# Layer 2 of a two-layer graph kernel: target rows loaded by halves, product and reduction in place of fused sums, one-hots compared on VectorE, turned back on TensorE and weighted on ScalarE

## The chip, the cores and the metric

The kernel runs on one core of a Trainium2 chip. The metric is the device time of one execution in microseconds. Before the change the median of 3 runs is 3197.01 us (3196.95 to 3200.81).

## What is computed

There are 6,250 nodes of 128 features and 206,250 edges, sorted by their target. Two layers follow each other, and after each the result is added to its input and normalised. The change touches the second layer alone (E edges, `src` and `dst` their ends):

```python
proj = feat @ fc_weight.T
el = proj[src]
er = proj[dst]
e = jnp.sum(jax.nn.leaky_relu(el + er, 0.2) * attn, axis=-1)
gate = jax.nn.sigmoid(jnp.sum(el * er, axis=-1))
w = jax.nn.sigmoid(e * gate)
neigh_sum = jax.ops.segment_sum(feat[src] * w[:, None], dst, num_segments=N)
neigh = neigh_sum / jnp.maximum(deg, 1.0)[:, None]
rst = (1.0 + eps[0]) * feat + neigh
```

## The kernel before, in words

The edges lie in 58 groups of 3,584, and each group covers one or more windows of 128 target nodes. A *body* is one group against one window; here there are 58 of them. A body has 7 steps (`NS`), a step 4 columns (`STEP`) of 128 edges, so a step handles 512 edges, with one edge of each column on each partition. Every engine runs the same loop over the bodies with the 7 steps written out, and all order between engines is by semaphores written by hand. Buffers have one slot for each of the 7 steps and come round once a body.

What a step does, in order of its data:

- **GpSimd** (line 1454) gathers, with four indirect DMAs, the rows `[proj, feat]` of the sources of 4 x 128 edges into `got`, 128 KB each. It waits for the step's indices and for the sum that frees the slot (`summed`, the step seven before).
- **The target one-hot**, turned so that partitions are nodes and columns are edges: ScalarE's `match` (lines 1561 and 1564) takes the absolute distance between each edge's target and the partition's node and then `relu(1 - distance)`, six steps ahead (`TURN`). The targets come by SP as 512 numbers in f32, the same on all partitions (`dst_b`, line 1386).
- **TensorE's `expand`** (line 1616), five steps ahead (`EXPAND`): 12 bf16 matmuls of the one-hot with the window's projection, which is kept as three bf16 parts, give `er` in PSUM.
- **VectorE** (lines 1522 to 1545): four fused product-sums of `el` and `er` give `q`; `larger` (line 1475) ends the leaky relu of the step before; an addition writes `el + er` over `er` in PSUM; `score` (line 1480), for the step before, is four fused product-sums with `attn`; `weigh` (line 1466), for two steps before, is four comparisons of the node numbers 0 to 127 with each edge's target, multiplied with `w`, and gives the weighted one-hot with partitions as edges; `gated` (line 1487) multiplies score and gate.
- **ScalarE** also takes the sigmoids (lines 1569 and 1595) and the leak 0.2 x (line 1597).
- **TensorE's `sum_rows`** (line 1623), two steps late (`LATE`), multiplies the gathered features with the weighted one-hot into `sum_ps`, in f32. In step 2 it leaves this out; in step 3 it waits for `add_body` (line 1492), VectorE's addition of the finished body into `sums`, and sums two steps.

SP issues, in one order in each body: the window's first node, three small loads for VectorE's `dl`, and then for each step the targets and the indices of the next body, once the present body has used them, with the two halves of the window's projection between (line 1394). Before the loop it loads 7 pairs of indices and targets, stores the 13 blocks of the projection's parts to HBM (line 1405), and then loads the first window. At the end of the loop each engine runs what the delays left over. After it the sums are turned, scaled and normalised, and stored.

The targets' flat row in HBM (`dst_row`) is written ahead of the layer, from a turned copy in PSUM (lines 1229 to 1307).

Of the kernel before, what the change touches and what calls it, by code (L numbers as in the profile page):

```python
# [21 lines left out]
I32 = mybir.dt.int32  # L22
ALU = mybir.AluOpType
# [4 lines left out]
P = 128  # L28
# [5 lines left out]
EXPAND = 5  # L34
TURN = 6
# [20 lines left out]
def graph_layers(nc, x, src, dst, edge_type, W_msg, b_msg, edge_embed, W_ih, W_hh, b_ih, b_hh,  # L56
# [41 lines left out]
    dst_row = nc.dram_tensor("dst_row", [1, NBT * P * P], F32).ap()  # L98
# [5 lines left out]
    with ExitStack() as whole:  # L104
# [1087 lines left out]
        with ExitStack() as ph:  # L1192
# [3 lines left out]
            d_row = sums[:, 0:NBT * P].rearrange("p (b e) -> p b e", e=P)  # L1196
# [131 lines left out]
        with ExitStack() as ph:  # L1328
# [4 lines left out]
            dst_b = work[:, 0:NS * STEP * P].rearrange("p (c e) -> p c e", c=NS)  # L1333
            apart1 = sb("apart1", [P, STEP * P], BF16, ph)
            idx1 = sb("idx1", [P, NS, STEP], I32, ph)
            win = sb("win", [P, 2, 3, D], BF16, ph)
            dl_in = sb("dl_in", [P, GROUP], F32, ph)
            first_dl = sb("first_dl", [P, 1], F32, ph)
            first_t = sb("first_t", [P, 1], F32, ph)
            at_now = sb("at_now1", [P, 1], I32, ph)  # L1340
            less = sb("less", [P, 1], F32, ph)
            pos = sb("pos", [P, 1], F32, ph)
            one1 = sb("one1", [P, 1], F32, ph)
# [9 lines left out]
            idx_in = [sem(f"idx_in1_{c}") for c in range(NS)]  # L1353
            gathered = [sem(f"gathered1_{c}") for c in range(NS)]
            dst_in = [sem(f"dst_in1_{c}") for c in range(NS)]
# [3 lines left out]
            less_done = sem("less_done")  # L1359
            apart_done = sem("apart_done1")  # L1360
            hot_done = sem("hot_done1")
            er_done = sem("er_done")
            q_done = sem("q_done")
            gate_done = sem("gate_done")
# [6 lines left out]
            dl_done = sem("dl_done1")  # L1371
# [5 lines left out]
            LATE = 2  # L1377

            with nc.Block() as block:
                @block.sync  # L1380
                def _(sp):
# [8 lines left out]
                    def load_idx(c, col):  # L1390
                        sp.dma_start(idx1[:, c, :], src_rows[:, bass.ds(col + c * STEP, STEP)]).then_inc(idx_in[c], 16)
# [20 lines left out]
                    with every_body(sp) as k:  # L1412
                        sp.wait_ge(less_done, k + 1)
                        sp.sem_inc(body_begun, 1)
                        load_first(k + 1)
                        col = column(sp, k)
                        sp.wait_ge(dl_done, k + 1)
                        sp.sem_inc(body_begun, 1)
                        sp.dma_start(dl_in[:], dst_rows[:, bass.ds(col, GROUP)]).then_inc(body_in, 16)
                        sp.dma_start(first_dl[:], first_row[:, bass.ds(k, 1)].to_broadcast([P, 1])).then_inc(body_in, 16)  # L1420
# [3 lines left out]
                        for c in range(NS):  # L1424
                            if c in (0, HALF + 1):
                                sp.wait_ge(er_done, NS * k + (HALF if c == 0 else NS) + 1)
                                sp.sem_inc(body_begun, 1)
                                load_window(c > 0, at_next)
                            sp.wait_ge(apart_done, NS * k + c + 1)
                            sp.sem_inc(body_begun, 1)  # L1430
# [9 lines left out]
                    for c in range(NS):  # L1440
                        sp.wait_ge(dst_in[c], bodies * 16 + 16)
                        sp.wait_ge(idx_in[c], bodies * 16 + 16)
# [111 lines left out]
                def _(act):  # L1554
# [36 lines left out]
                    with every_body(act) as k:  # L1591
                        for c in range(NS):
# [6 lines left out]
                            if c == 1:  # L1599
                                offset(k + 1)  # L1600
# [174 lines left out]
```

## Time and profile before

| | before |
|---|---|
| median of 3 runs | 3197.01 us |
| the profiled execution | 3197.61 us |
| its span | 3195.5 us |
| busy: PE, DVE, ACT, POOL | 67%, 78%, 51%, 67% of the span |
| mean granted TensorE clock | 0.768 of full speed |
| layer 2's loop | from about 1,075 to 3,156 us of the span |

Times are microseconds, unless ns is said. PE is TensorE, DVE VectorE, ACT ScalarE, POOL GpSimd, SP the engine that issues most DMAs. A row of instructions has the line of the kernel, the engine, the operation, what is written and read, its form and count; then the busy time and the mean of one in ns, then the idle time of the engine in front of them with what ended it ("issue" is idle time in which the engine waited for nothing that the profile shows). In a timeline the first two numbers are the start and the length.

### The profile page before, as it was taken

Reading aid. Unit: us, or ns where it says so; the run is one execution under the profiler, and the core shown is the slowest. Engines: PE = TensorE matmul, PEld = TensorE weight load, DVE = VectorE, ACT = ScalarE, POOL = GpSimd, SP = SyncE. Lnnn points to the kernel's source line nnn. Section 1 sums busy time; section 2 is a strip of 40 time slices with the busy share of each in tenths; the row PEclk is TensorE's granted clock in tenths of the full one; section 3 lists DMA queues with packets and bytes.
Section 4 is the critical chain, followed back from the end, with each engine's and each line's share of the span. In section 5 each row is a group of like instructions: output and inputs, shape, how many; then the busy total and the mean of one; then the engine's idle time right before and its main releaser. Section 6 shows DMA issues by size and latency. Waiting matters only on the chain. (4 is left out here: it accounts for less than half of the span.)

```text
span 3195.5 us, 64915 instructions
## 1 busy us (share of the span) xinstructions
PE 2132.5 (67%) x13842; PEld 1728.3 (54%) x13842; DVE 2493.8 (78%) x12793; ACT 1623.8 (51%) x3531; POOL 2141.0 (67%) x2223
## 2 busy tenths in 40 slices
PE   1899999999988455556555555555555555555554
PEld 1577777777744445555554554444554545454543
DVE  6777777777736688888888887888888878888887
ACT  2565565555633454544544554445444544444455
POOL 3576766776710277777777777777777777777772
PEclk9999999999998776666666666667667666666665
DMA  8222222222210665555555555555655566556653
GB/s 148 85 72 70 73 69 69 72 69 70 71 54 27 204 173 159 159 168 163 160 162 166 163 157 165 165 162 157 168 162 162 157 168 164 159 159 168 163 159 102
DMA packets 357885, 425.07 MB, mean 133 GB/s; under 512 B 174163, under 2 KB 242141, under 8 KB 357740
## 3 DMA queue, kind: packets, MB, share of 16 engines
q0 software_dynamic: 103728, 266.13, 30.3%
q1 hardware_dynamic: 251800, 156.64, 18.7%
q8 instruction: 63, 1.03, 0.1%
q10 hardware_dynamic: 2212, 0.60, 0.1%
q14 instruction: 82, 0.67, 0.1%
HBM read 399.44 MB, written 23.70 MB: 132 GB/s over the span
## 5 line engine op out<-in xcount | busy, mean ns | idle before, releaser
L1454 POOL DMA_INDIRECT got<-rows,idx x1624 | 1551.7, 955 | 548.6 <-issue 506.9
L1623 PE MATMUL sum_ps<-whot,got 128*128 128x128 f32 x3264 | 689.7, 381 | 637.9 <-DVE whot L1466 567.7
L1623 PEld LDWEIGHTS sum_ps<-whot,got 128*128 128x128 f32 x3264 | 594.5, 273 | 725.7 <-DVE whot L1466 635.5
L1616 PE MATMUL er_ps<-win,hot_t 128*128 128x128 bf16 x4932 | 532.2, 287 | 280.3 <-ACT hot_t L1564 242.9
L768 POOL DMA_INDIRECT got<-x_rows,idx x532 | 545.0, 1025 | 245.9 <-issue 156.6
L1522 DVE CUSTOM_DVE_ANT_0 small_rows<-got,er_ps 128x128 f32<-128x128 f32 x1624 | 370.2, 284 | 383.0 <-DMA got<-rows,idx 356.8
L1616 PEld LDWEIGHTS er_ps<-win,hot_t 128*128 128x128 bf16 x4932 | 473.5, 135 | 321.8 <-ACT hot_t L1564 271.9
L923 ACT CAST work<-c_ps 128x318 bf16<-128x318 f32 x1092 | 456.1, 431 | 336.3 <-PE c_ps L999 327.5
L950 PE MATMUL span_ps<-x_parts,work 128*126 128x393 bf16 x2756 | 609.9, 331 | 0.0
L1466 DVE TENSOR_SCALAR whot<-iota_f,dl,w_s 128x128 f32<-128x128 f32 x1632 | 460.0, 359 | 4.0 <-ACT w_s L1569 4.0
L1597 ACT ACTIVATE small_rows<-er_ps 128x512 f32<-128x512 f32 x406 | 242.5, 597 | 377.6 <-DVE er_ps L1534 375.5
L950 PEld LDWEIGHTS span_ps<-x_parts,work 128*126 128x126 bf16 x2756 | 371.2, 135 | 94.5 <-issue 2.4
L1480 DVE CUSTOM_DVE_ANT_0 small_rows<-small_rows,a_all 128x128 f32<-128x128 f32 x1628 | 378.7, 288 | 0.0
L1561 ACT ACTIVATE apart<-work,less 128x512 bf16<-128x512 f32 x406 | 289.7, 714 | 166.0 <-DMA work<-dst_row 165.9
L865 DVE TENSOR_SCALAR right<-codes_f,now 128x318 bf16<-128x318 f16 x1092 | 363.0, 339 | 0.0
L999 PE MATMUL c_ps<-right,left 128*128 128x318 bf16 x1092 | 320.3, 301 | 62.4 <-DVE right L865 61.9
L1564 ACT ACTIVATE hot_t<-apart,one 128x512 bf16<-128x512 bf16 x406 | 293.0, 722 | 36.0
L1595 ACT ACTIVATE gate_s<-q_s 128x4 f32<-128x4 f32 x406 | 83.2, 205 | 427.7 <-DVE q_s L1522 415.2
L1534 DVE TENSOR_TENSOR er_ps<-got,er_ps 128x512 f32<-128x512 f32 x406 | 280.7, 691 | 0.0
L1475 DVE TENSOR_TENSOR small_rows<-small_rows,er_ps 128x512 f32<-128x512 f32 x407 | 277.7, 682 | 0.0
L863 DVE TENSOR_SCALAR left<-iota_h,now 128x119 bf16<-128x119 f16 x1092 | 267.0, 245 | 3.8 <-DVE hot L810 2.5
L999 PEld LDWEIGHTS c_ps<-right,left 128*128 128x128 bf16 x1092 | 105.9, 97 | 131.7 <-DVE right L865 61.4
(240 smaller groups left out, 1848.9 us busy)
## 6 DMA issues: line engine op xcount, KB each, us to landing
work<-dst_row SPq DMA_DIRECT2D x413, 256.0 KB, 3.9
got<-rows,idx POOLq DMA_INDIRECT x1624
win<-parts SPq DMA_DIRECT2D x118, 96.0 KB
got<-x_rows,idx POOLq DMA_INDIRECT x532
idx<-src_rows SPq DMA_DIRECT2D x413, 2.0 KB, 3.6
parts<-split SPq DMA_DIRECT2D x13, 384.0 KB, 7.0
x_rows<-x_parts SPq DMA_DIRECT2D x2, 2320.5 KB
rows<-nodes SPq DMA_DIRECT2D x13, 256.0 KB, 2.6
```

Source lines behind the costliest of these rows:

```text
L768: pool.indirect_dma_start(got[:, c, i, 0:3 * D], None, x_rows, bass.IndirectOffsetOnAxis(ap=idx[:, c, i:i + 1], axis=0)).then_inc(gathered ...
L865: dve.tensor_scalar(right[:, s, :], codes_f[:], now[:, h, 1, t:t + 1], None, ALU.is_equal).then_inc(made, 1)
L923: act.copy(cols_sb[:, h, :, t * W:(t + 1) * W], c_ps[:, (CG * h + t) % CB, 0:HW].rearrange("p (h d) -> p h d", d=W)).then_inc(c_copied, 1)
L950: mm = pe.matmul(span_ps[0:ROWS, h, 0:PW], cols_sb[:, h, b, :], x_parts[:, b, 0:PW], start=(b == 0), stop=(b == HI - 1))
L999: pe.matmul(c_ps[:, (CG * h + t) % CB, 0:HW], left[:, s, :], right[:, s, :], start=True, stop=True).then_inc(counted, 1)
L1454: pool.indirect_dma_start(got[:, c, i, :], None, rows, bass.IndirectOffsetOnAxis(ap=idx1[:, c, i:i + 1], axis=0)).then_inc(gathered[c], 16)
L1466: m = dve.tensor_scalar(whot[:, c, i, :], iota_f[:], dl[:, at:at + 1], w_s[:, c, i:i + 1], ALU.is_equal, ALU.mult)
L1480: mm = dve.tensor_tensor_reduce(l_s[:, i, :], l_s[:, i, :], a_all[:], 1.0, 0.0, ALU.mult, ALU.add, e_s[:, c, i:i + 1])
L1522: mm = dve.tensor_tensor_reduce(pr_s[:, i, :], el[:, i, :], er[:, i, :], 1.0, 0.0, ALU.mult, ALU.add, q_s[:, c, i:i + 1])
L1564: act.activation(hot_t[:, c, :], apart1[:], ACT.Relu, scale=-1.0, bias=one1[:]).then_inc(hot_done, 1)
L1616: mm = pe.matmul(er_ps[:, c, i * D:(i + 1) * D], hot_t[:, c, i * P:(i + 1) * P], win[:, int(c >= HALF), part, :], start=(part == 0), stop= ...
L1623: mm = pe.matmul(sum_ps[:, 0:P], got[:, c, i, D:2 * D], whot[:, c, i, :], start=(c == 0 and i == 0), stop=(c == NS - 1 and i == STEP - 1))
```

## The change

- SP loads targets and indices in two halves of a body, steps 0 to 2 and 3 to 6, each behind the landing of the last gathers of that half, in the order indices, targets, window. The targets are 16-bit integers. The three loads for `dl` are gone; the first node is still loaded.
- GpSimd waits for indices twice a body in place of seven times.
- `q` and the score are each one product of 512 and one `tensor_reduce` over the last axis, which waits for the product.
- The turned one-hot is one comparison of 512 on VectorE, five steps ahead; the node numbers are one small addition a body.
- Once `larger` has read a step's `er`, TensorE turns the one-hot back into its place in PSUM, with four matmuls with the identity; ScalarE copies it to `whot` with `w` as scale. `weigh` on VectorE and `match` on ScalarE are gone. `EXPAND` goes from 5 to 4.

The diff, cut to its core:

```diff
-EXPAND = 5
-TURN = 6
+EXPAND = 4
+TURN = 5
...
-    dst_row = nc.dram_tensor("dst_row", [1, NBT * P * P], F32).ap()
+    dst_row = nc.dram_tensor("dst_row", [1, NBT * P * P], I16).ap()
...
+            half_of = ((0, HALF), (HALF, NS - HALF))
...
-                    def load_dst(c, col):
-                        sp.dma_start(dst_b[:, c, :],
-                                     dst_row[:, bass.ds(col * P + c * STEP * P, STEP * P)].to_broadcast([P, STEP * P])
-                                     ).then_inc(dst_in[c], 16)
+                    def load_dst(h, col):
+                        c, m = half_of[h]
+                        sp.dma_start(dst_b[:, c:c + m, :],
+                                     dst_row[:, bass.ds(col * P + c * STEP * P, m * STEP * P)
+                                             ].to_broadcast([P, m * STEP * P])).then_inc(dst_in[h], 16)
...
-                    for c in range(NS):
-                        load_idx(c, col)
-                        load_dst(c, col)
+                    for h in range(2):
+                        load_idx(h, col)
+                        load_dst(h, col)
...
-                        for c in range(NS):
-                            if c in (0, HALF + 1):
-                                sp.wait_ge(er_done, NS * k + (HALF if c == 0 else NS) + 1)
-                                sp.sem_inc(body_begun, 1)
-                                load_window(c > 0, at_next)
-                            sp.wait_ge(apart_done, NS * k + c + 1)
-                            sp.sem_inc(body_begun, 1)
-                            load_dst(c, col_next)
+                        for h, c in ((0, HALF - 1), (1, NS - 1)):
                             sp.wait_ge(gathered[c], 16 * STEP * k + 16 * STEP)
                             sp.sem_inc(body_begun, 1)
-                            load_idx(c, col_next)
+                            load_idx(h, col_next)
+                            sp.wait_ge(hot_done, NS * k + c + 2)
+                            sp.sem_inc(body_begun, 1)
+                            load_dst(h, col_next)
+                            sp.wait_ge(er_done, NS * k + c + 2)
+                            sp.sem_inc(body_begun, 1)
+                            load_window(h, at_next)
...
-                    def weigh(c, n):
-
-                        dve.wait_ge(w_done, n + 3)
-                        for i in range(STEP):
-                            at = c * STEP + i
-                            m = dve.tensor_scalar(whot[:, c, i, :], iota_f[:], dl[:, at:at + 1], w_s[:, c, i:i + 1],
-                                                  ALU.is_equal, ALU.mult)
-                        m.then_inc(whot_done, 1)
+                    def match(c, k):
+
+                        m = NS * k + c
+                        dve.wait_ge(dst_in[int(c >= HALF)], 16 * k + 16)
+                        dve.wait_ge(node_done, k + 1)
+                        dve.wait_ge(turned_back, m - TURN + 1)
+                        dve.tensor_scalar(hot_t[:, c, :], dst_b[:, c, :], node_no[:], None, ALU.is_equal
+                                          ).then_inc(hot_done, 1)
...
-                        for i in range(STEP):
-                            mm = dve.tensor_tensor_reduce(l_s[:, i, :], l_s[:, i, :], a_all[:], 1.0, 0.0,
-                                                          ALU.mult, ALU.add, e_s[:, c, i:i + 1])
-                        mm.then_inc(e_done, 1)
+                        dve.tensor_tensor(l_s[:], l_s[:], a_all[:].unsqueeze(1).to_broadcast([P, STEP, D]), ALU.mult
+                                          ).then_inc(e_ready, 1)
+                        dve.wait_ge(e_ready, n + 2)
+                        dve.tensor_reduce(e_s[:, c, :], l_s[:], AX.X, ALU.add).then_inc(e_done, 1)
...
+                            dve.tensor_tensor(pr_s[:], el, er, ALU.mult).then_inc(q_ready, 1)
+                            dve.wait_ge(q_ready, n + 1)
+                            dve.tensor_reduce(q_s[:, c, :], pr_s[:], AX.X, ALU.add).then_inc(q_done, 1)
...
+                            match((c + TURN) % NS, k + (c + TURN) // NS)
                             score((c - 1) % NS, n - 1)
...
-                            dve.wait_ge(summed, n + 1)
-                            weigh((c - 2) % NS, n - 2)
                             gated((c - 1) % NS, n - 1)
...
+                    def weigh(c, n):
+
+                        act.wait_ge(turned_back, n + 3)
+                        act.wait_ge(w_done, n + 2)
+                        act.wait_ge(summed, n + 2)
+                        for i in range(STEP):
+                            m = act.activation(whot[:, c, i, :], er_ps[:, c, i * P:(i + 1) * P], ACT.Copy,
+                                               scale=w_s[:, c, i:i + 1])
+                        m.then_inc(whot_done, 1)
...
-                            match((c + TURN) % NS, k + (c + TURN) // NS)
                             weight((c - 1) % NS, n - 1)
+                            weigh((c - 1) % NS, n - 1)
...
+                    def turn_back(c, n):
+                        pe.wait_ge(l_done, n + 3)
+                        for i in range(STEP):
+                            mm = pe.matmul(er_ps[:, c, i * P:(i + 1) * P], hot_t[:, c, i * P:(i + 1) * P], ident_b[:],
+                                           start=True, stop=True)
+                        mm.then_inc(turned_back, 1)
...
-                            pe.wait_ge(l_done, n + 1)
+                            pe.wait_ge(whot_done, n + 1)
                             expand((c + EXPAND) % NS, k + (c + EXPAND) // NS)
...
+                            turn_back((c - 1) % NS, n - 1)
```

## Rows read from the trace of the kernel before

**Rows 1.** Stretches: busy us (instructions) of each engine, clock, DMA share, GB/s.

```profile
1200.00:3100.00 1900.00, 1080.62 (x7536) 960.10 (x7534) 1556.61 (x8774) 945.01 (x1992) 1440.51 (x1508) 0.66 0.59 162
```

**Rows 2.** Costliest groups, line 1454; then its ns min/median/max, first and last start.

```profile
L1454 POOL DMA_INDIRECT got<-rows,idx x1624 | 1551.7, 955 | 548.6 <-issue 506.9
...
L1454 POOL DMA_INDIRECT got<-rows,idx x1624: 943/949/1069, 1079.3 to 3141.0; - x181
```

**Rows 3.** Groups by form, VectorE, 1,200 to 3,100 us.

```profile
L1522 DVE CUSTOM_DVE_ANT_0 small_rows<-got,er_ps 128x128 f32<-128x128 f32 x1506 | 343.5, 284 | 343.4 <-DMA got<-rows,idx 341.0
```

**Rows 4.** Timeline of VectorE, the loop's first step and the next one's start.

```profile
1109.59 0.29 DVE L1522 CUSTOM_DVE_ANT_0 small_rows<-got,er_ps 128x128 f32<-128x128 f32 x1 [23.80 <-PE er_ps L1616]
...
1110.43 0.68 DVE L1475 TENSOR_TENSOR small_rows<-small_rows,er_ps 128x512 f32<-128x512 f32 x1
...
1111.62 0.28 DVE L1480 CUSTOM_DVE_ANT_0 small_rows<-small_rows,a_all 128x128 f32<-128x128 f32 x1
...
1112.47 1.11 DVE L1466 TENSOR_SCALAR whot<-iota_f,dl,w_s 128x128 f32<-128x128 f32 x4
1113.50 0.15 DVE L1487 TENSOR_TENSOR eg_s<-e_s,gate_s 128x4 f32<-128x4 f32 x1
1113.57 0.28 DVE L1522 CUSTOM_DVE_ANT_0 small_rows<-got,er_ps 128x128 f32<-128x128 f32 x1
```

**Rows 5.** Groups by form, VectorE, ahead of layer 2's loop.

```profile
L865 DVE TENSOR_SCALAR right<-codes_f,now 128x318 bf16<-128x318 f16 x1092 | 363.0, 339 | 0.0
...
L1167 DVE TENSOR_TENSOR d_s<-d_s,z_s 128x512 f32<-128x512 f32 x13 | 9.0, 692 | 0.5
...
L1245 DVE CAST split<-rest 128x512 bf16<-128x512 f32 x13 | 5.6, 427 | 0.4
...
L600 DVE TENSOR_REDUCE of_k<-work 128x23 f32<-128x1334 f32 x1 | 1.5, 1533 | 0.0
...
L532 DVE TENSOR_REDUCE least<-sums 126x1 f32<-126x1152 f32 x1 | 1.3, 1344 | 0.0
```

**Rows 6.** Timeline of ScalarE, the last stage.

```profile
3164.64 1.63 ACT L1687 ACTIVATE nodes<-nodes,offset_s,rstd 128x128 f32<-128x128 f32 x4
```

**Rows 7.** DMA issues, 1,200 to 3,100 us: count, KB each, median us to landing.

```profile
work<-dst_row SPq DMA_DIRECT2D x376, 256.0 KB, 3.9
...
first_t<-first_row SPq DMA_DIRECT2D x54, 0.5 KB, 2.6
```

**Rows 8.** Timeline, VectorE's and SP's answer to a step's landing.

```profile
2010.17 0.29 DVE L1522 CUSTOM_DVE_ANT_0 small_rows<-got,er_ps 128x128 f32<-128x128 f32 x1 [0.51 <-DMA got<-rows,idx]
...
2011.01 0.35 SPq L1386 DMA_DIRECT2D work<-dst_row  x1
```

**Rows 9.** Timeline, the loop's end: GpSimd, VectorE, TensorE.

```profile
3140.97 0.95 POOL L1454 DMA_INDIRECT got<-rows,idx  x1 [0.30 <-issue]
...
3145.05 0.29 DVE L1522 CUSTOM_DVE_ANT_0 small_rows<-got,er_ps 128x128 f32<-128x128 f32 x1 [0.94 <-DMA got<-rows,idx]
...
3151.77 3.78 PE L1623 MATMUL sum_ps<-whot,got 128*128 128x128 f32 x16 [1.51 <-DVE whot L1466]
...
3155.68 0.29 DVE L1492 TENSOR_TENSOR sums<-sums,sum_ps 128x128 f32 x1 [2.51 <-PE sum_ps L1623]
```

**Rows 10.** Timeline, the loop's start: SP and GpSimd.

```profile
1075.58 0.35 SPq L1383 DMA_DIRECT2D first_t<-first_row  x1
...
1083.70 15.93 SPq L1405 DMA_DIRECT2D parts<-split  x13
...
1116.47 0.95 POOL L1454 DMA_INDIRECT got<-rows,idx  x1 [12.34 <-PE sum_ps L1623]
...
1130.68 0.94 POOL L1454 DMA_INDIRECT got<-rows,idx  x1 [4.40 <-PE sum_ps L1623]
```

**Rows 11.** Stretches, as in rows 1.

```profile
1094.00:1099.00 5.00, 0.00 (x0) 0.00 (x0) 0.00 (x0) 4.86 (x8) 3.78 (x5) 0.50 1.08 381
```

**Rows 12.** Costliest groups, layer 0's gathers.

```profile
L768 POOL DMA_INDIRECT got<-x_rows,idx x532 | 545.0, 1025 | 245.9 <-issue 156.6
```

More of the change, by code:

```diff
@@ L22 @@
 I32 = mybir.dt.int32
+I16 = mybir.dt.int16
 ALU = mybir.AluOpType
@@ L1195, in graph_layers @@
             dst_f = sb("dst_f", [P, TILES], F32, ph)
-            d_row = sums[:, 0:NBT * P].rearrange("p (b e) -> p b e", e=P)
+            d_row = sums[:, 0:NBT * P // 2].bitcast(I16).rearrange("p (b e) -> p b e", e=P)
             both_ps = psum("both_ps", [P, NBT * P + NTL], F32, ph)
@@ L1352, in graph_layers @@
             sum_ps = psum("sum_ps1", [P, 512], F32, ph)
-            idx_in = [sem(f"idx_in1_{c}") for c in range(NS)]
+            idx_in = [sem(f"idx_in1_{h}") for h in range(2)]
             gathered = [sem(f"gathered1_{c}") for c in range(NS)]
-            dst_in = [sem(f"dst_in1_{c}") for c in range(NS)]
+            dst_in = [sem(f"dst_in1_{h}") for h in range(2)]
             first_in = sem("first_in")
@@ L1363, in graph_layers @@
             q_done = sem("q_done")
+            q_ready = sem("q_ready")
+            e_ready = sem("e_ready")
             gate_done = sem("gate_done")
@@ L1439, in _ @@
                         sp.wait_ge(win_in[h], bodies * 16 + 16)
-                    for c in range(NS):
-                        sp.wait_ge(dst_in[c], bodies * 16 + 16)
-                        sp.wait_ge(idx_in[c], bodies * 16 + 16)
+                    for h in range(2):
+                        sp.wait_ge(dst_in[h], bodies * 16 + 16)
+                        sp.wait_ge(idx_in[h], bodies * 16 + 16)
                     sp.sem_inc(body_begun, 1)
@@ L1501, in _ @@
                     dve.memset(er_ps[:, NS - 1, :], 0.0).then_inc(zeros_set, 1)
-                    dve.memset(one1[:], 1.0).then_inc(zeros_set, 1)
-                    dve.tensor_tensor_reduce(pr_s[:, 0, :], ident[:], iota_f[:], -1.0, 0.0,
+                    dve.memset(hot_t[:, NS - 1, :], 0.0).then_inc(zeros_set, 1)
+                    dve.tensor_tensor_reduce(pr_s[:, 0, :], ident[:], iota_f[:], 1.0, 0.0,
                                              ALU.mult, ALU.add, pos[:]).then_inc(zeros_set, 1)
-                    dve.memset(dl[:], -1.0).then_inc(dl_done, 1)
                     dve.wait_ge(zeros_set, 9)
-                    dve.wait_ge(dl_done, 1)
-                    dve.sem_inc(w_done, 1)
+                    dve.sem_inc(hot_done, 1)
+                    number(0)
+                    for c in range(TURN):
+                        dve.wait_ge(dst_in[int(c >= HALF)], 16)
+                        dve.wait_ge(node_done, 1)
+                        dve.tensor_scalar(hot_t[:, c, :], dst_b[:, c, :], node_no[:], None, ALU.is_equal
+                                          ).then_inc(hot_done, 1)
                     dve.sem_inc(leaked, 1)
@@ L1520, in _ @@
                             dve.wait_ge(er_done, n + 2)
[L1521 to L1524 removed]
+                            dve.tensor_tensor(pr_s[:], el, er, ALU.mult).then_inc(q_ready, 1)
+                            dve.wait_ge(q_ready, n + 1)
+                            dve.tensor_reduce(q_s[:, c, :], pr_s[:], AX.X, ALU.add).then_inc(q_done, 1)
                             larger((c - 1) % NS, n - 1)
                             if c == LATE:
[L1527 to L1528 removed]
+                                dve.wait_ge(body_in, 16 * k + 16)
                                 dve.sem_inc(body_begun, 1)
                                 dve.reg_mov(now, dve.value_load(at_now[0:1, 0:1], min_val=0, max_val=N - 1))
[L1531 to L1532 removed]
+                                number(k + 1)
                             dve.wait_ge(q_done, n + 1)
@@ L1547, in _ @@
                     score(NS - 1, last)
-                    weigh(NS - 2, last - 1)
                     gated(NS - 1, last)
-                    weigh(NS - 1, last)
                     add_body(dve.snap(before, min_val=0, max_val=N - 1), bodies)
@@ L1643, in _ @@
                                 sum_rows((c - LATE) % NS, n - LATE)
+                            turn_back((c - 1) % NS, n - 1)
                     bodies = pe.value_load(bodies_i[0:1, 0:1], min_val=1, max_val=MAXB)
+                    turn_back(NS - 1, bodies * NS - 1)
                     for c in range(NS - LATE, NS):
```

77 lines of the change are left out of this document (20 added, 57 removed).

## The prediction, made before the change was run

> **What bounds the kernel now.** I read the busy time by stretches first, then the groups of instructions, then the timeline. Layer 2 runs from about 1,080 to 3,156 us: 58 bodies of 7 steps, 406 steps. In its even middle [rows 1] VectorE looks like the bound, with 1,557 of 1,900 us busy (82%) against 76% for GpSimd. But GpSimd's busy time leaves out the issue between two gathers: 1,900 us hold 1,508 gathers, one every 1.260 us, and the group [rows 2] has a median of 0.949 us for one, and behind nearly all of them an idle bit put down to "issue", some 0.30 us. So GpSimd has no slack: 4 gathers make a step of 5.04 us, 28 a body of 35.3 us. The check is VectorE's side: its first instruction of a step waits 341 us for gathers that have not landed [rows 3], and nothing else holds VectorE for long. Where it does not wait, a step takes it 3.98 us (from 1109.59 to 1113.57 [rows 4]). The reader is to see that the engine with the highest share has 1 us in 5 to spare and the one below it has none.
>
> **VectorE, per step.** From the same rows [rows 4]: the four narrow product-sums of q take 0.84 us, the maximum and the sum 1.19 together, the four of the score 0.85, the four weightings 1.03, the gated product 0.07. The change makes of each set of four a product of 512 and a reduction of 512 that waits for it. A 512-wide product in a chain of dependent ones costs 0.692 + 0.5/13 = 0.73 [rows 5]. The reductions of 1,152 and 1,334 elements took 1.344 and 1.533, so 1.04 ns for an element, and 512 take 0.68; instructions that don't wait for each other overlap by some 0.08, so 0.59 for q's (the maximum follows, independent) and 0.72 for the score's (the gated product waits for it). So q goes from 0.84 to 1.32, the score from 0.85 to 1.45: the wide form is dearer. The weightings leave (1.03). The comparison with 16-bit numbers comes in: no row has this type. The nearest in size and output is the cast of 512 to bf16, 0.427, which I take, 0.35 with the overlap; the ends are 0.339 (a 16-bit comparison of 318) and 0.692 (a full-rate 512). A step: 1.32 + 1.19 + 0.35 + 1.45 + 0.07 = 4.38 us, 0.40 more than before and still 0.66 under GpSimd's 5.04. At the dear end it is 4.64. **VectorE gets slower and it costs nothing in the middle**; its cover is the wait of rows 3, and above 5.04 us a step each further 0.1 us would cost 41 us.
>
> **ScalarE and TensorE.** ScalarE was busy 945/377 = 2.5 us a step [rows 1]. It loses two 512-wide activations and gets four scaled copies of 128, which took 1.63 for four elsewhere [rows 6]; even with nothing taken off, 4.1 is below 5.04. The weighting stands behind the sigmoid and ahead of the next gate and leak, which nobody needs before VectorE's next step. TensorE adds four bf16 matmuls to 1,081/377 = 2.9 us; the twelve of an expansion are part of that, so this is well under 1 us. Turning back waits for the maximum of the same step, and the next expansion and sums queue behind it; ScalarE's weighting waits for it, and VectorE's comparison only two steps later. All of it lies beside the gathers.
>
> **SP, and the new wait.** A body's DMA issues go from 20 to 8. GpSimd's own waits get fewer, which is worth nothing: its idle bit is as long within a step as between two. What matters is when the target rows come. Their second half (steps 3 to 6, 512 KB) is asked for only when step 6's gathers have landed, behind the index load: 0.84 us after that landing, if idx and dst follow as now [rows 8]. It lands after some 5.2 us: 256 KB take 3.9, next to nothing takes 2.6 [rows 7], so 1.3 more for the next 256 KB; the ends are 3.9 (bytes free) and 7.8 (all bytes). VectorE asks for it in step 5, in the comparison for step 3 of the next body. So in every body VectorE stands in step 5 until 6.0 us after step 6's gathers have landed, with its score, gated product and step 6 queued behind. Does GpSimd feel it? It may refill the first buffer of a body only after that buffer's rows of the body before are summed, which TensorE does in step 3 after VectorE's addition of the body. From the landing of step 6: 6.0, rest of step 5 1.87 (0.35 + 0.73 + 0.72 + 0.07), four steps 17.5, the small node number at most 0.15, step 3 up to the addition 0.73 + 0.59 + 1.19 + 0.29 = 2.80, half of sixteen matmuls 1.9 [rows 9]: 30.3 us. GpSimd comes there 29 gathers after the last one of that step 6, which started 4.1 us before its landing [rows 9]: 36.5 - 4.1 = 32.5 us. Slack 2.2 us: the lag is made good within the body, and the middle stays at GpSimd's pace. **Change in the middle: 0.**
>
> **The start.** GpSimd stands still twice, 12.34 and 4.40 us [rows 10], because five steps of buffers are full and TensorE waits for windows, which wait for 13 stores of the projection's parts. SP issues 15 loads ahead of these, 8.12 us; now 5, so the stores start up to 10 x 0.54 = 5.4 us sooner. The DMA engines are full then, at 381 GB/s [rows 11]; 0.9 MB fewer is 2.4 us at least. I take 3.5. The second stop comes from the next body's rows being asked for late in a slow first round; with half 0 asked for as soon as step 2's gathers are there, I take 3 of the 4.1 us beyond the usual bit. Together -6.5; ends -2.4 and -9.5.
>
> **The end.** The last body also waits for target rows, of a body that never comes. Before, step 6's landing to the last addition takes 3155.97 - 3145.05 = 10.9 us [rows 9]. After: 6.0 + 1.87 + step 6 4.38 + maximum, score and gated product 2.2 + sigmoid and weighting 1.63 + last sum 1.9 + 0.3 = 18.3. **+7.4**; ends +5 and +11 (landing).
>
> **The gathers' own length.** Mean 955 against median 949 ns [rows 2]: 6 ns x 1,624 = 10 us is lost to something that stretches single ones, 6 ns for each of the weightings, which leave. In layer 0 the mean is 1,025 [rows 12] beside twice the 1,092 sixteen-bit comparisons of the layer [rows 5] (line 863 has one for each of line 865): 76 x 532 / 2,184 = 18 ns for each. The 406 new ones so cost 2.4 to 7.5 us; I take 6, near layer 0's, as those are the 16-bit ones. Net -4; ends -10 and +12 (layer 0's loss by comparison width, doubled and more).
>
> **Sum.** The profiled execution took 3197.6 us (span 3195.5 and 2.1 around it), 0.6 above the median of the runs. 3197.6 - 6.5 - 4 + 7.4 = 3194.5, so 3194 against the median. About 0.2%, 6.4 us, can be told from no change: the forecast is **no change to speak of**, with its own range 3184 to 3207.
>
> **Rivals.**
> (a) Port. Stretched gathers are rows 2's mean above the median, and if they come from the time that VectorE's comparing instructions hold something GpSimd needs, then four of 0.36 us a step become one of 0.43, and 10 us become 3: -7 instead of -4, and with a start at its better half 3188. For it: the surplus is small where few 16-bit comparisons run. Against: layer 0's 18 ns each. The Trainium skill has this as a rule (SBUF — State Buffer, Who interferes with whom): a VectorE instruction in a two-port mode, tensor_scalar among them, shuts GpSimd out of the port pair that they share for its whole length, while ScalarE has ports of its own; the trace agrees that there is a loss, and bounds it at 10 us here.
> (b) Starved GpSimd, the other side. If the half load takes its dear end (7.8) and the comparison runs at full rate (five of them, 0.26 dearer each), the chain above grows by 2.6 + 1.3 to 34.2, 1.7 over the 32.5. The chain spans two bodies, so this comes 29 times: 49 us, and 3 at the end: 3246. It decides from 2.2 us more than my chain. For it: no row shows 512 KB loads or 16-bit integers. Against: each alone stays under the slack, or nearly.
> (c) The new comparisons stretch the gathers by 17 us where 10 are saved, with the start at its poor end of -2.4: 3197 - 2.4 + 7 + 7.4 = 3209. For it: layer 0's 18 ns came with narrower ones.
> (d) GpSimd's bit of 0.30 us is its waits after all, and goes at the step borders: up to 406 x 0.3 = 122 us, 3072. Against: it is the same inside a step.
>
> **Chances.** Forecast 0.60 (0.10 of it beyond 0.2% faster, 0.06 slower); (a) 0.15, of which 0.10 faster; (b) 0.17; (c) 0.05; (d) 0.03. Faster 0.23, same 0.49, slower 0.28. The range 3182 to 3240 takes in the forecast, (a), (c) and most of (b), and leaves out (d) and the far part of (b).
>
> **What would show it.** Right: one gather every 1.25 to 1.26 us in the middle, VectorE's share up to some 87%, a VectorE wait for the target rows once a body at the new comparison, the first stop of GpSimd shorter by some 4 us, and 18 us from the last landing to the last addition. Wrong: gathers waiting for TensorE's sums at the first step of a body (b), a VectorE step above 5.04 us, gathers closer than 1.25 us (d), or a mean gather below 0.95 or above 0.96 us.

## The result, and the profile after

The change makes the kernel slower: 3255.81 us (median of 8 runs, 3249.08 to 3261.36) against 3198.48 us (8 runs of the kernel before beside them, 3190.87 to 3201.27). The ratio is 1.018, interval 1.0166 to 1.0195. "No change", 3194 us, was wrong, and so was the range, which ended at 3240.

The profiled execution took 3244.16 us with a span of 3242.1, so it is 12 us faster than the median after; the profiled pair differs by 46.6 us of span, and it is these 46.6, of the 57 between the medians, that can be looked for in the traces. The costliest groups of the kernel after:

```profile
L1451 POOL DMA_INDIRECT got<-rows,idx x1624 | 1597.6, 984 | 541.3 <-issue 484.7
...
L1464 DVE TENSOR_SCALAR hot_t<-work,node_no 128x512 bf16<-128x512 int16 x406 | 152.5, 376 | 233.8 <-DMA work<-dst_row 233.8
L1527 DVE TENSOR_TENSOR small_rows<-got,er_ps 128x512 f32<-128x512 f32 x406 | 279.2, 688 | 42.1 <-issue 25.0
...
L1537 DVE TENSOR_TENSOR er_ps<-got,er_ps 128x512 f32<-128x512 f32 x406 | 279.5, 688 | 0.0
L1481 DVE TENSOR_TENSOR small_rows<-small_rows,a_all 128x512 f32<-128x512 f32 x407 | 278.5, 684 | 0.0
L1477 DVE TENSOR_TENSOR small_rows<-small_rows,er_ps 128x512 f32<-128x512 f32 x407 | 275.9, 678 | 0.7 <-issue 0.7
```

The first row answers to [rows 2]: the same 1,624 gathers of the same size, now 984 ns in the mean in place of 955. Their idle time is 7 us less (541.3 against 548.6), their busy time 46 us more (1597.6 against 1551.7). The gathers' line by itself (min, median and max in ns, first and last start; then what its engine waited for, in us and times):

```profile
L1451 POOL DMA_INDIRECT got<-rows,idx x1624: 940/946/1477, 1081.0 to 3181.2; - x181
...
  issue: 484.7, 1468
...
  PE sum_ps L1610: 48.1, 128
...
  DMA idx<-src_rows: 8.5, 28
```

The median is not longer but shorter, 946 against 949 [rows 2]; the longest is 1477 where it was 1069. So a minority of the gathers is stretched, and much. Of the 48.1 us that it waited for TensorE's sums, 9.7 are the two stops of the start (below), and the 126 other waits have 0.30 us each, the bit that stands between any two gathers: GpSimd is not starved. The middle, in the columns of [rows 1]:

```profile
1200.00:3100.00 1900.00, 1114.85 (x8832) 994.67 (x8832) 1594.48 (x3049) 829.77 (x2631) 1451.27 (x1474) 0.70 0.46 133
```

1,474 gathers in place of 1,508: one every 1.289 us, where 1.25 to 1.26 were expected. VectorE has 84%, still below the pace of GpSimd. The start and the end, in the timeline:

```profile
1077.28 0.35 SPq L1382 DMA_DIRECT2D first_t<-first_row  x1
...
1080.16 17.08 SPq L1407 DMA_DIRECT2D parts<-split  x13
...
1111.74 0.94 POOL L1451 DMA_INDIRECT got<-rows,idx  x1 [5.73 <-PE sum_ps L1610]
...
1125.56 0.94 POOL L1451 DMA_INDIRECT got<-rows,idx  x1 [3.97 <-PE sum_ps L1610]
...
3181.17 0.94 POOL L1451 DMA_INDIRECT got<-rows,idx  x1 [0.30 <-issue]
...
3189.03 0.35 DVE L1464 TENSOR_SCALAR hot_t<-work,node_no 128x512 bf16<-128x512 int16 x1 [2.67 <-DMA work<-dst_row]
...
3202.26 0.29 DVE L1494 TENSOR_TENSOR sums<-sums,sum_ps 128x128 f32 x1 [3.72 <-PE sum_ps L1610]
```

The two stops of [rows 10] are shorter by 7.0 us together. From the start of the last gather to the end of the last addition there are now 21.4 us; in [rows 9] they were 15.0. With the layer beginning 1.7 us later in this execution (first gather at 1081.0 against 1079.3), the balance is 1.7 + 46 (longer gathers) - 7 (stops) + 6.4 (end) = 47, against 46.6 measured. **All of the profiled pair's loss is in the length of single gathers.**

Which ones? VectorE and GpSimd in the timeline, at four places:

```profile
2009.71 0.95 POOL L1451 DMA_INDIRECT got<-rows,idx  x1 [0.30 <-issue]
2010.04 0.35 DVE L1464 TENSOR_SCALAR hot_t<-work,node_no 128x512 bf16<-128x512 int16 x1
2010.30 0.69 DVE L1481 TENSOR_TENSOR small_rows<-small_rows,a_all 128x512 f32<-128x512 f32 x1
...
2014.71 0.95 POOL L1451 DMA_INDIRECT got<-rows,idx  x1 [0.30 <-PE sum_ps L1610]
2014.72 0.71 DVE L1481 TENSOR_TENSOR small_rows<-small_rows,a_all 128x512 f32<-128x512 f32 x1
...
2019.45 0.67 DVE L1481 TENSOR_TENSOR small_rows<-small_rows,a_all 128x512 f32<-128x512 f32 x1
...
2019.71 1.23 POOL L1451 DMA_INDIRECT got<-rows,idx  x1 [0.30 <-issue]
...
2040.23 0.69 DVE L1481 TENSOR_TENSOR small_rows<-small_rows,a_all 128x512 f32<-128x512 f32 x1
2040.28 1.46 POOL L1451 DMA_INDIRECT got<-rows,idx  x1 [0.30 <-issue]
```

Where the score's product (line 1481) starts 0.6 us into a gather, the gather keeps its 0.95 us. Where it starts just after the gather, the gather keeps it too. Where it is running when the gather starts, the gather takes 1.23 or 1.46 us. A count over all gathers of the trace says the same (stretched: longer than 965 ns; stretch: what is beyond 949 ns, where the rows of single lines count shorter gathers as negative and the two totals leave them out):

```
VectorE instruction     operands       gathers that    of these     stretch
                                       it overlaps     stretched    us
L1481 score product     SBUF, SBUF     452             241          60.3
L1527 q product         SBUF, PSUM     504               0          -1.8
L1477 larger            SBUF, PSUM     473               0          -1.6
L1537 el + er           SBUF, PSUM     405               1          -1.2
L1529 q's reduction     SBUF           403               0          -1.4
L1484 score reduction   SBUF           498             241          60.1
L1464 comparison        SBUF           429              91          18.8
all 1,624 gathers                                       243          61.4
the kernel before, all 1,624                            177          12.2

start of L1481 from the gather's start, us    -0.6   -0.3   -0.1    0.0   +0.1   +0.3
products of line 1481                            7    132     31     46     57     60
mean stretch, us                              0.00   0.28   0.49   0.08   0.06   0.00
```

The score's reduction and the comparison have high counts because they stand next to the product, right behind it and 0.26 us ahead of it. Sorted by what VectorE runs when the gather starts, 183 of the 243 stretched gathers start under the product (57.5 us) and 58 under the comparison (3.5 us). The 0.06 us at +0.1 are the comparison's.

The three other 512-wide instructions with two operands are as long, 678 to 688 ns in the groups above, and stretch nothing; they read one operand from PSUM (`er_ps` in the rows). The score's product alone reads both, `l_s` (`small_rows` in the rows) and `a_all`, from SBUF.

### The profile page after: what moved, and what is told of

Read it like the earlier page. It is cut to its first block and busy times, and to the rows that moved or that the text cites. A ratio compares the mean times of both kernels' runs of the same rounds, so it can differ in the third digit from the quotient of the medians.

```text
span 3242.1 us, 58526 instructions
## 1 busy us (share of the span) xinstructions
PE 2203.8 (68%) x15458; PEld 1795.2 (55%) x15458; DVE 2573.8 (79%) x6694; ACT 1512.4 (47%) x4276; POOL 2182.4 (67%) x2223
## 5 line engine op out<-in xcount | busy, mean ns | idle before, releaser
L1451 POOL DMA_INDIRECT got<-rows,idx x1624 | 1597.6, 984 | 541.3 <-issue 484.7
L1596 PEld LDWEIGHTS er_ps<-win,hot_t 128*128 128x128 bf16 x4920 | 420.7, 127 | 342.4 <-DVE hot_t L1464 309.6
L1563 ACT ACTIVATE whot<-er_ps,w_s 128x128 f32<-128x128 f32 x1628 | 464.0, 368 | 164.9 <-PE er_ps L1603 139.9
L1555 ACT ACTIVATE w_s<-eg_s 128x4 f32<-128x4 f32 x407 | 83.6, 205 | 722.1 <-DVE eg_s L1489 722.1
L1464 DVE TENSOR_SCALAR hot_t<-work,node_no 128x512 bf16<-128x512 int16 x406 | 152.5, 376 | 233.8 <-DMA work<-dst_row 233.8
L1527 DVE TENSOR_TENSOR small_rows<-got,er_ps 128x512 f32<-128x512 f32 x406 | 279.2, 688 | 42.1 <-issue 25.0
L1484 DVE TENSOR_REDUCE e_s<-small_rows 128x4 f32<-128x512 f32 x407 | 279.3, 686 | 14.1
L1529 DVE TENSOR_REDUCE q_s<-small_rows 128x4 f32<-128x512 f32 x406 | 278.5, 686 | 14.0
L1603 PE MATMUL er_ps<-ident_b,hot_t 128*128 128x128 bf16 x1628 | 199.6, 259 | 124.7 <-DVE small_rows L1477 124.7
L1481 DVE TENSOR_TENSOR small_rows<-small_rows,a_all 128x512 f32<-128x512 f32 x407 | 278.5, 684 | 0.0
```

Source lines behind the costliest of these rows:

```text
L1451: pool.indirect_dma_start(got[:, c, i, :], None, rows, bass.IndirectOffsetOnAxis(ap=idx1[:, c, i:i + 1], axis=0)).then_inc(gathered[c], 16)
L1484: dve.tensor_reduce(e_s[:, c, :], l_s[:], AX.X, ALU.add).then_inc(e_done, 1)
L1527: dve.tensor_tensor(pr_s[:], el, er, ALU.mult).then_inc(q_ready, 1)
L1563: m = act.activation(whot[:, c, i, :], er_ps[:, c, i * P:(i + 1) * P], ACT.Copy, scale=w_s[:, c, i:i + 1])
L1596: mm = pe.matmul(er_ps[:, c, i * D:(i + 1) * D], hot_t[:, c, i * P:(i + 1) * P], win[:, int(c >= HALF), part, :], start=(part == 0), stop= ...
```

## The experiments

Four theories were put against each other. **Two operands:** a long VectorE instruction that reads both operands from SBUF holds up a gather that starts under it. **Work:** VectorE's longer step, in whatever form, is what costs. **Comparison:** the new 16-bit `tensor_scalar` stretches the gathers (the prediction's rival (c)). **Late targets:** the half load comes late and starves GpSimd (rival (b)). The narrow score, the wide score alone, the product from PSUM and the targets asked for first ran beside 15 runs of the kernel before, median 3190.37 us; the other four beside 21 on another chip, median 3193.45 us.

**The score as before, all else as after.**

```diff
-dve.tensor_tensor(l_s[:], l_s[:], a_all[:].unsqueeze(1).to_broadcast([P, STEP, D]), ALU.mult
-                  ).then_inc(e_ready, 1)
-dve.wait_ge(e_ready, n + 2)
-dve.tensor_reduce(e_s[:, c, :], l_s[:], AX.X, ALU.add).then_inc(e_done, 1)
+for i in range(STEP):
+    mm = dve.tensor_tensor_reduce(l_s[:, i, :], l_s[:, i, :], a_all[:], 1.0, 0.0,
+                                  ALU.mult, ALU.add, e_s[:, c, i:i + 1])
+mm.then_inc(e_done, 1)
```

> The kernel after, with the score's sums as four fused product-sums of 128 again; all else as after. Theory (the 512-wide product of the score, which reads both operands from SBUF, holds up GpSimd's gathers): the mean gather falls from 0.984 us to about 0.955, as before the change, and the time from 3256 us to 3195 to 3210. Rival (the 16-bit comparison stretches the gathers): mean gather and time stay within 10 us of after. Rival (the late half load starves GpSimd): time stays, as the wait for the half load stays.

3186.48 us (3182.02 to 3189.5, 10 runs), ratio 0.9982 (0.9972 to 0.9992). The gathers' group:

```profile
L1451 POOL DMA_INDIRECT got<-rows,idx x1624 | 1545.7, 952 | 539.5 <-issue 492.4
```

Undoing this one part takes the whole loss away, and 952 ns is even less than the 955 of [rows 2]. The time came out somewhat below what had been expected of it. The stretch is 9.7 us. The comparison is still in this kernel, so rival (c) falls; so are the late targets, for which VectorE now waits longer, because its own step is shorter (waits of VectorE, 1,200 to 3,100 us: us in total, times, longest us):

```profile
DVE hot_t L1464 <- DMA work<-dst_row: 330.9, 54, 7.3
```

That is 6.1 us a body, and GpSimd does not feel it, as its waits for the sums stay at 0.30 us each (24.4 us in 80): rival (b) falls as well.

**The wide score alone, in the kernel before.** The same edit the other way round (a semaphore that layer 2 does not use elsewhere stands for `e_ready`).

```diff
-for i in range(STEP):
-    mm = dve.tensor_tensor_reduce(l_s[:, i, :], l_s[:, i, :], a_all[:], 1.0, 0.0,
-                                  ALU.mult, ALU.add, e_s[:, c, i:i + 1])
-mm.then_inc(e_done, 1)
+dve.tensor_tensor(l_s[:], l_s[:], a_all[:].unsqueeze(1).to_broadcast([P, STEP, D]), ALU.mult
+                  ).then_inc(e_ready, 1)
+dve.wait_ge(e_ready, n + 4)
+dve.tensor_reduce(e_s[:, c, :], l_s[:], AX.X, ALU.add).then_inc(e_done, 1)
```

> The kernel before, with only the score's sums changed to a 512-wide product and a reduction. Theory: the mean gather rises from 0.955 to some 0.98 us and the time by 30 to 60 us, to 3230 to 3260. Both rivals: the time stays at 3198 within 6 us, as neither the comparison nor the loads are changed and VectorE has time to spare.

3240.33 us (3236.33 to 3242.01, 4 runs), ratio 1.0152 (1.0135 to 1.0169), which is 50 us.

```profile
L1455 POOL DMA_INDIRECT got<-rows,idx x1624 | 1597.4, 984 | 547.0 <-issue 496.0
```

984 ns, as in the kernel after, and a stretch of 60.9 us. This part is sufficient by itself, and the rest of the change is not needed for the loss. The two runs do not yet tell "two operands" from "work", since the wide form is also 0.5 us longer.

**The product with one operand in PSUM.** In the kernel after, `larger` writes its result over `er` in PSUM, the score's product reads it there, and turning back, which overwrites that place, waits for the product.

```diff
-dve.tensor_tensor(l_s[:], r_s[:], er_of(c), ALU.max).then_inc(l_done, 1)
+dve.tensor_tensor(er_of(c), r_s[:], er_of(c), ALU.max).then_inc(l_done, 1)
...
-dve.tensor_tensor(l_s[:], l_s[:], a_all[:].unsqueeze(1).to_broadcast([P, STEP, D]), ALU.mult
+dve.tensor_tensor(l_s[:], er_of(c), a_all[:].unsqueeze(1).to_broadcast([P, STEP, D]), ALU.mult
...
-pe.wait_ge(l_done, n + 3)
+pe.wait_ge(e_ready, n + 2)
```

> The kernel after, with the leaky relu's maximum written back to its place in PSUM and the score's wide product reading it there, so that one operand comes from SBUF and one from PSUM; turning back waits for the product in place of the maximum. Theory: hardly any stretched gather is left, mean 0.945 to 0.950 us, time 3180 to 3198. Rival (the comparison stretches the gathers): mean above 0.975, time above 3240. Rival (the late half load): time above 3240.

3179.94 us (3177.16 to 3181.91, 6 runs), ratio 0.9964 (0.9952 to 0.9977).

```profile
L1451 POOL DMA_INDIRECT got<-rows,idx x1624 | 1537.9, 947 | 541.5 <-issue 501.9
```

All instructions are still there, and VectorE is as busy as after (2568.7 us against 2573.8). What has moved is the place where `larger` writes and the product reads, and the stretch is down to 2.3 us. "Work" falls. Of the 30 gathers still stretched 28 start under the comparison (1.9 us). The change with this edit is faster than the kernel before.

**An unused product, both operands in SBUF.** To the kernel before, a product of 512 is added in each step ahead of `larger`, of two constant tiles that lie in SBUF, into a tile that nothing reads.

```diff
+spare = sb("spare", [P, STEP, D], F32, ph)
...
+dve.tensor_tensor(spare[:], iota_f[:].unsqueeze(1).to_broadcast([P, STEP, D]),
+                  ident[:].unsqueeze(1).to_broadcast([P, STEP, D]), ALU.mult)
```

> The kernel before with one more instruction a step on VectorE ahead of the maximum: a 512-wide product of two constants that both lie in SBUF, its result unused. VectorE's step grows by 0.6 us to 4.6 us, under the gathers' 5.04. Theory (a 512-wide product with both operands in SBUF holds up the gathers): mean gather 0.975 to 1.0 us, time up by 30 to 70 us. Rival (VectorE's longer step is what costs): the same rise in this run and in the next.

3230.64 us (3226.84 to 3234.63, 4 runs), ratio 1.0125 (1.0109 to 1.0141): 37 us. The mean gather is just under the 975 ns that were expected. Its two groups:

```profile
L1455 POOL DMA_INDIRECT got<-rows,idx x1624 | 1581.0, 974 | 549.5 <-issue 513.0
...
L1476 DVE TENSOR_TENSOR spare<-iota_f,ident 128x512 f32<-128x512 f32 x407 | 279.6, 687 | 0.0
```

and its timeline:

```profile
2111.95 0.69 DVE L1476 TENSOR_TENSOR spare<-iota_f,ident 128x512 f32<-128x512 f32 x1
2112.01 1.43 POOL L1455 DMA_INDIRECT got<-rows,idx  x1 [0.30 <-issue]
...
2205.06 0.68 DVE L1476 TENSOR_TENSOR spare<-iota_f,ident 128x512 f32<-128x512 f32 x1
2205.36 1.20 POOL L1455 DMA_INDIRECT got<-rows,idx  x1 [0.30 <-issue]
...
2219.39 0.74 DVE L1476 TENSOR_TENSOR spare<-iota_f,ident 128x512 f32<-128x512 f32 x1
2219.41 0.95 POOL L1455 DMA_INDIRECT got<-rows,idx  x1 [0.30 <-issue]
```

**The same product, one operand in PSUM.** One operand is exchanged, and the place and the length stay the same.

```diff
-                  ident[:].unsqueeze(1).to_broadcast([P, STEP, D]), ALU.mult)
+                  er_of(c), ALU.mult)
```

> As the run with the extra product, at the same place and of the same length, but one of its operands lies in PSUM. Theory: mean gather 0.950 to 0.960 us, time within 8 us of before. Rival (VectorE's longer step is what costs): up by as much as with both operands in SBUF.

3192.53 us (3189.61 to 3197.01, 10 runs), ratio 1.0002 (0.9993 to 1.0011): nothing. Groups and timeline:

```profile
L1455 POOL DMA_INDIRECT got<-rows,idx x1624 | 1545.2, 951 | 549.7 <-issue 503.5
...
L1476 DVE TENSOR_TENSOR spare<-iota_f,er_ps 128x512 f32<-128x512 f32 x407 | 276.4, 679 | 0.0
```

```profile
2104.03 0.68 DVE L1476 TENSOR_TENSOR spare<-iota_f,er_ps 128x512 f32<-128x512 f32 x1
2104.08 0.94 POOL L1455 DMA_INDIRECT got<-rows,idx  x1 [0.30 <-issue]
...
2123.82 0.68 DVE L1476 TENSOR_TENSOR spare<-iota_f,er_ps 128x512 f32<-128x512 f32 x1
2124.12 0.95 POOL L1455 DMA_INDIRECT got<-rows,idx  x1 [0.30 <-issue]
```

This pair decides. 407 products of 0.69 us, 276 to 280 us of VectorE's time, cost 37 us with both operands in SBUF and nothing with one: VectorE has that time to spare, and what counts is where the operands lie. In the second kernel none of the 505 gathers that the product overlaps is stretched by it (mean stretch -0.003 us at every distance); in the first the product that starts 0.3 or 0.1 us ahead of the gather stretches it by 0.25 and 0.47 us.

**The targets asked for first.** In the kernel after, SP's order in each half becomes targets, window, indices.

```diff
 for h, c in ((0, HALF - 1), (1, NS - 1)):
-    sp.wait_ge(gathered[c], 16 * STEP * k + 16 * STEP)
-    sp.sem_inc(body_begun, 1)
-    load_idx(h, col_next)
     sp.wait_ge(hot_done, NS * k + c + 2)
...
     load_window(h, at_next)
+    sp.wait_ge(gathered[c], 16 * STEP * k + 16 * STEP)
+    sp.sem_inc(body_begun, 1)
+    load_idx(h, col_next)
```

> The kernel after, with SP's order turned round: each half's targets and window ahead of its indices, so that the targets no longer wait behind the landing of the gathers. Theory: VectorE's wait for targets (234 us) all but goes and the end gets shorter by 6 to 8 us, but the gathers stay stretched, mean 0.97 to 1.0 us; the time 3235 to 3260. Rival (the late half load starves GpSimd): time falls to 3190 to 3205.

3217.1 us (3213.38 to 3219.11, 4 runs), ratio 1.0084 (1.0065 to 1.0102): below the 3235 to 3260 us that I had expected by the two operands. VectorE's wait for targets is gone, and with it the loss at the end: 14.7 us from the start of the last gather to the end of the last addition (3158.89 to 3173.63), where the kernel after has 21.4. Another 8.3 us between the two traces lie ahead of layer 2, where the code is the same. From the first gather to the last this one is 14.0 us shorter (2,086.2 against 2,100.2), as its gathers are still stretched but less:

```profile
L1451 POOL DMA_INDIRECT got<-rows,idx x1624 | 1583.0, 975 | 541.4 <-issue 487.3
```

46.9 us of stretch, 45.5 of it in gathers that overlap the score's product. What I had not thought of: without that wait VectorE stands elsewhere against the gathers. It now waits for the gathers (233 times in 371 steps), and 114 products start 0.35 to 0.05 us ahead of a gather where 169 did. The price of such an instruction is not a constant; it hangs on where it falls.

**Both together.** The edits of the product from PSUM and of the targets first, in one kernel.

```diff
+dve.tensor_tensor(l_s[:], er_of(c), a_all[:].unsqueeze(1).to_broadcast([P, STEP, D]), ALU.mult
...
+pe.wait_ge(e_ready, n + 2)
...
     load_window(h, at_next)
+    sp.wait_ge(gathered[c], 16 * STEP * k + 16 * STEP)
```

> The product read from PSUM and SP's targets ahead of its indices, together. If the two add up: the product's 3180 us less the shorter end, 6 to 8 us, so 3170 to 3176, with VectorE's wait for targets gone and the mean gather at 0.947 us. If the earlier 512 KB loads collide with the gathers, no faster than 3180.

3173.85 us (3168.92 to 3174.98, 5 runs), ratio 0.9939 (0.9925 to 0.9952): the fastest version here, faster than both kernels.

```profile
L1451 POOL DMA_INDIRECT got<-rows,idx x1624 | 1536.5, 946 | 541.7 <-issue 491.7
...
3118.18 0.95 POOL L1451 DMA_INDIRECT got<-rows,idx  x1 [0.30 <-issue]
...
3132.40 0.29 DVE L1494 TENSOR_TENSOR sums<-sums,sum_ps 128x128 f32 x1 [3.45 <-PE sum_ps L1610]
```

With the gathers unstretched (1.4 us), the middle does not change with the targets' order (2,039.9 us from the first gather to the last, 2,041.4 with the product from PSUM alone), and the end takes 14.5 us (3118.18 to 3132.69) in place of 21.4. So the late targets cost some 7 us at the end and nothing in the middle.

**The kernel before, its score from PSUM.** The narrow sums stay; `larger` writes to PSUM, the sums read there, and the next expansion waits for the score in place of `larger`.

```diff
-dve.tensor_tensor(l_s[:], r_s[:], er_of(c), ALU.max).then_inc(l_done, 1)
+dve.tensor_tensor(er_of(c), r_s[:], er_of(c), ALU.max).then_inc(l_done, 1)
...
-    mm = dve.tensor_tensor_reduce(l_s[:, i, :], l_s[:, i, :], a_all[:], 1.0, 0.0,
+    mm = dve.tensor_tensor_reduce(l_s[:, i, :], er_ps[:, c, i * D:(i + 1) * D], a_all[:], 1.0, 0.0,
...
-pe.wait_ge(l_done, n + 1)
+pe.wait_ge(e_done, n)
```

> The kernel before with the maximum written back to PSUM and the four narrow product-sums of the score reading it there, with attn from SBUF. Theory: part of the 12 us by which single gathers are stretched goes; mean 0.948 to 0.955 us, time 3 to 10 us below before. If the four weightings caused all of the stretching: mean 0.955 and no change.

3185.15 us (3182.13 to 3192.82, 10 runs), ratio 0.9981 (0.9972 to 0.9991).

```profile
L1454 POOL DMA_INDIRECT got<-rows,idx x1624 | 1542.3, 950 | 549.4 <-issue 507.5
```

The kernel before had the same loss in small: 12.2 us of stretch became 5.6, and 99 of the 100 gathers still stretched start under a weighting of line 1466. In the kernel before itself 155 of the 177 start under a narrow sum of the score (11.0 us) and 20 under a weighting (0.9 us), so what the weightings cost hangs on where they fall as well.

## Why the prediction was wrong

- **What bounds the kernel: right.** GpSimd sets the pace. With the unused product that reads one operand from PSUM, 276 us of added VectorE work changed nothing.
- **VectorE's step, right.** 4.38 us was forecast; the loop's first step takes 4.42 (the q products of steps one and two start at 1106.44 and 1110.86). Product and reduction took the 0.68 to 0.69 us each that the rows of other lines gave. The comparison takes 0.35 where I took 0.43.
- **The new wait, right in its place and in its effect, too long in its size.** VectorE waits 4.1 us a body for the targets in the kernel after and 6.1 with the narrow score. The 512 KB load lands after 4.2 us where I took 5.2 (the kernel after, 1,200 to 3,150 us: wait in us, times, longest; count, KB, median us to landing):

```profile
DVE hot_t L1464 <- DMA work<-dst_row: 220.5, 54, 5.1
...
work<-dst_row SPq DMA_DIRECT2D x54, 512.0 KB, 4.2
```

  GpSimd never stands for it: rival (b), at 0.17 the one that I feared most, did not happen, though the time came out where it would have put it, and beyond. A time alone would have "confirmed" it.
- **The start, right as a sum, with luck.** -7.0 against -6.5, but otherwise shared: the first stop lost 6.6 us where I took 3.5, and the second 0.4 where I took 3.0. The stores begin 2.88 us after the layer's first load in place of 8.12 us [rows 10], 5.2 us sooner (forecast: up to 5.4).
- **The end, right as a sum, in part with luck.** +6.4 against +7.4. The last comparison starts 7.9 us after the start of the last gather (3181.17 to 3189.03) where 4.1 + 6.0 = 10.1 were forecast, and from there to the end of the last addition it takes 13.5 us in place of 12.3; the two errors partly cancel. The weightings on ScalarE take 1.14 us a step there, not 1.63.
- **"The gathers' own length": the step that failed.** It said -4 us, ends -10 and +12; measured was +46 us in the profiled pair. I read the mean above the median of [rows 2] rightly as a loss of single gathers, but put all of it on the comparing instructions, at 6 ns for each weighting, and then priced only what the change does to comparisons. The change also makes the score one 0.69 us product with both operands in SBUF. I costed this for VectorE's own time alone, and there had found a cover. In the kernel before the evidence was there: of its 177 stretched gathers 155 overlap the narrow sums of the score (line 1480), and 174 the weightings, which follow them directly. Counting by the line that overlaps does not tell the two apart; sorting by what runs at the gather's start does (155 and 20, above). The 638 gathers that overlap the sums of q (line 1522, the same instruction with one operand in PSUM) would have told it too: none of them is stretched.
- **Layer 0's price, taken from the wrong instruction.** I charged layer 0's longer gathers to its 2,184 sixteen-bit comparisons. The layer also has 76 `tensor_tensor` comparisons that read both operands, `iota_f` and `dl`, from SBUF (group and timeline of the kernel before):

```profile
L810 DVE TENSOR_TENSOR hot<-iota_f,dl 128x896 bf16<-128x896 f32 x76 | 82.2, 1081 | 0.0
...
230.30 1.08 DVE L810 TENSOR_TENSOR hot<-iota_f,dl 128x896 bf16<-128x896 f32 x1
...
230.47 1.74 POOL L768 DMA_INDIRECT got<-x_rows,idx  x1 [0.30 <-issue]
```

  Of 40.6 us of stretch in layer 0, 32.2 lie in the 58 gathers that start under one of these or under the short two-operand comparison just ahead of it (line 806), and 7.7 in the gathers that start under the sixteen-bit ones, which makes 3.5 ns for each of those and not 18. A price for a long instruction with two operands in SBUF, 32.2 / 76 = 0.42 us, stood in the trace before the change.
- **The comparison, a small part.** In the kernel after, one that starts 0 to 0.9 us into a gather leaves it at its median. One that starts 0.10 to 0.22 us ahead of the gather stretches it, by 0.01 to 0.12 us in the kernel with the product from PSUM. Over the layer the gathers that start under it lose 3.5 us in the kernel after and 1.9 with the product out of the way, where I had 6 in the sum. Neither rival (a) nor (c) was on the right instruction.

I named the place where the answer stands and used half of it. The Trainium skill (SBUF — State Buffer, Who interferes with whom) says of the same shared ports that a VectorE instruction with two inputs in SBUF, and `tensor_tensor` by name, contends with GpSimd instructions that read SBUF, and that one with at most one input there, outside the two-port modes, does not. The pair of unused products agrees: 974 ns against 951. The same section says that a probe did not see `tensor_tensor` stall DMAs, and infers that descriptors need only the write side of the ports; these gathers were stretched by it, so the Trainium skill could have been read either way. Of the two-port modes it says as well that whoever comes first holds the ports for the whole instruction and the other blocks. The rows show this for a product with two operands, which starts 0.06 us ahead of the gather and stretches it to 1.43 us. They do not show it for the gather: a product that starts 0.3 us into one keeps its 0.68 us (55 of them in the run with the unused product in SBUF). By the rule for two operands the predicted sum would have had a term for the 407 products, and the forecast would have been slower.

That the gather is sensitive near its start only is measured (the second table of the result). That this is because it then reads its indices from SBUF was not tried, and is an inference.

## What to carry to other kernels

Where GpSimd's gathers set the pace, price each VectorE instruction twice: by its own time, and by where its operands lie. A long product of two SBUF operands, hidden on VectorE, cost 37 us here as an unused addition and 50 us as the score's (0.09 and 0.12 us for each of 407); the unused product with one operand in PSUM cost nothing, and moving one operand there turned a change of +1.8% into one of -0.4%, and with the targets asked for first -0.6%. When single instructions of the bounding engine are longer than their median, sort them by what ran at their start, not by what overlaps them.

## What was not expected of the hardware

- A gather of 128 rows (0.946 us) is open to this only near its start: a product of 0.69 us that begins 0.3 us ahead of it adds 0.28 us, 0.1 us ahead 0.49, and of the 284 unused products that begin with a gather or later in it none stretches it. What is added is what is left of the product, 0.39 and 0.59 us, less 0.1 us.
- The other way round the product pays, and little. In the run with the unused product in SBUF, the 24 that begin less than 0.04 us ahead of a gather leave it at 0.94 to 0.95 us and take 0.72 to 0.76 us themselves in place of 0.69; the 8 that begin 0.045 to 0.053 us ahead stretch it to 1.45 or 1.46.
- Four fused sums of 128 in a row, both operands in SBUF, stretch a gather by at most 0.12 us (the sum that runs at its start; 0.07 in the mean of the 155 gathers of the kernel before), and reading one operand from PSUM gave back 6.6 us over the layer; for one product of 512, with the same operands and the same work, it gave back 59. As these numbers read, the gather waits for the end of the instruction that runs, and a short one ends soon.
